# A graph-attention kernel on one core: its first four batches prepared in another order

### What is the reference?

```python
h = jnp.maximum(_layernorm(x, axis=-1), 0.0)
q, k, v = (split_heads(h @ W.T) for W in (Wq, Wk, Wv))
a = jnp.einsum('bhnd,bhmd->bhnm', q, k) * D ** -0.5 + (adj + adj)[:, None]
row_nonzero = jnp.any(a != 0, axis=-1, keepdims=True)
p = softmax(where(row_nonzero, a, -inf));  p = where(isnan(p), 0, p)
o = jnp.einsum('bhnm,bhmd->bhnd', p, v)       # heads joined again
x = x + o @ Wo.T
```

### What does the change do?

- **Loads.** SyncE issues all weight loads. Wq and Wk come in quarters of 128 columns (256 KB each, in pieces of 512 bytes), a quarter of each together, in the order in which `qk_chunk` uses them; Wv and Wo whole. Order on the queue: x of 0 and 1, quarters 0 and 1, x of 2 and 3, quarters 2 and 3, Wv, adjacency of 0 and 1, then behind a wait for the first two statistics x of 4 and 5 and Wo. ScalarE issues none.
- **High and low parts** of Wq and Wk are made quarter by quarter (128x512), so `w_high` and `w_low` count ten instead of four.
- **Four batches** instead of two are normalised in rows and transposed on TensorE (`hn` has four buffers); the way over xT begins with batch 4, and its loads for batches 2 and 3 go.
- **TensorE's beginning** is written out: twelve products of the identity with itself into bank_b, transposes of 0 and 1, chunk 0 of the first pair, transposes of 2, chunk 1, transposes of 3, chunks 2 and 3, values of 0; then steps from -1. The values of batch 0 thus stand behind all four chunks of the first pair, not behind two.
- **ScalarE** begins with one exponential of a constant, which loads its table; its casts, h_hi and saves are written out to match, and Wo is cast behind the save of v of batch 0. **VectorE** likewise; its steps begin at -4 behind the split of Wv, SyncE's at -4 behind the loads above.

The diff, cut to its core:

```diff
-        hn = [blocks[1][:, i, :, :].rearrange("p h q -> p (h q)") for i in range(2)]
+        hn = [blocks[1][:, i, :, :].rearrange("p h q -> p (h q)") for i in range(BODY)]
...
-        w_in = [sem(f"w_in{i}") for i in range(4)]
+        qk_w_in = [[sem(f"w_in_{n}{c}") for n in "qk"] for c in range(KC)]
+        v_w_in = sem("w_in_v")
+        o_w_in = sem("w_in_o")
...
+            def load_weight(i, src, cols, signal):
+                sp.dma_start(stage[i].rearrange("p (c n) -> p c n", c=KC)[:, :, cols],
+                             src.rearrange("(c p) n -> p c n", p=P)[:, :, cols]).then_inc(signal, 16)
+            def load_qk_weights(c):
+                for i, src in enumerate((wqT, wkT)):
+                    load_weight(i, src, slice(P * c, P * c + P), qk_w_in[c][i])
             load_x(Batch(0, 0))
+            load_qk_weights(0)
+            load_qk_weights(1)
             load_x(Batch(0, 2))
+            load_qk_weights(2)
+            load_qk_weights(3)
+            load_weight(2, wvT, slice(0, D), v_w_in)
+            load_adj(Batch(0, 0))
+            sp.wait_ge(stats_done, 2)
+            load_x(Batch(0, 4))
+            load_weight(3, woT, slice(0, D), o_w_in)
...
-                    if half == 0 and not (b - 1).within(B):
-                        pe.wait_ge(w_low, i + 1)
+                    if not (b - 2).within(B):
+                        pe.wait_ge(w_low, 2 * c + i + 1)
...
-            transposed_rows(Batch(0, 0))
-            transposed_rows(Batch(0, 1))
-            steps(pe, step, drain, first=-3)
+            b0, b1, b2, b3 = (Batch(0, n) for n in range(BODY))
+            pe.wait_ge(ident_set, 2)
+            for _ in range(WARMING):
+                pe.matmul(bank_b[:, 0:P], ident[:], ident[:], start=True, stop=True)
+            transposed_rows(b0)
+            transposed_rows(b1)
+            pe.wait_ge(hT_low, 2)
+            qk_chunk(b0, 0, bank_a)
+            transposed_rows(b2)
+            qk_chunk(b0, 1, bank_b)
+            transposed_rows(b3)
+            pe.wait_ge(qk_saved, 1)
+            qk_chunk(b1, 0, bank_a)
+            pe.wait_ge(qk_saved, 2)
+            qk_chunk(b1, 1, bank_b)
+            pe.wait_ge(w_low, 2 * KC + 1)
+            pe.wait_ge(hT_low, 4)
+            values(b0)
+            steps(pe, step, drain, first=-1)
...
-            def load_weight(i, src):
-                act.dma_start(stage[i].rearrange("p (c n) -> p c n", c=KC),
-                              src.rearrange("(c p) n -> p c n", p=P)).then_inc(w_in[i], 16)
-            def high_weight(i):
-                act.wait_ge(w_in[i], 16)
-                nc.scalar.copy(w_hi[i][:].rearrange("p c n -> p (c n)"), stage[i]).then_inc(w_high, 1)
+            def high_weight(i, cols, signal):
+                act.wait_ge(signal, 16)
+                nc.scalar.copy(w_hi[i][:, :, cols],
+                               stage[i].rearrange("p (c n) -> p c n", c=KC)[:, :, cols]).then_inc(w_high, 1)
+            def high_qk_weights(c):
+                for i in range(2):
+                    high_weight(i, slice(P * c, P * c + P), qk_w_in[c][i])
+            def high_output_weight():
+                high_weight(3, slice(0, D), o_w_in)
...
-            load_weight(0, wqT)
-            load_weight(1, wkT)
-            load_weight(2, wvT)
-            load_weight(3, woT)
-            first_high_hT(Batch(0, 0))
-            high_weight(0)
-            first_high_hT(Batch(0, 1))
-            high_weight(1)
-            high_weight(2)
-            steps(act, step, drain, first=-3, output_weight=high_weight)
+            b0, b1, b2, b3 = (Batch(0, n) for n in range(BODY))
+            act.wait_ge(const_set, 3)
+            nc.scalar.activation(sums[:, 0, 0:1], consts[:, 0:1], ACT.Exp)
+            high_qk_weights(0)
+            first_high_hT(b0)
+            first_high_hT(b1)
+            high_qk_weights(1)
+            high_qk_weights(2)
+            save_qk(b0, 0, bank_a)
+            first_high_hT(b2)
+            high_qk_weights(3)
+            save_qk(b0, 1, bank_b)
+            first_high_hT(b3)
+            high_weight(2, slice(0, D), v_w_in)
+            save_qk(b1, 0, bank_a)
+            save_qk(b1, 1, bank_b)
+            save_v(b0)
+            steps(act, step, drain, first=-1, output_weight=high_output_weight)
...
-            first, second = Batch(0, 0), Batch(0, 1)
-            for b in (first, second):
-                dve.wait_ge(x_in[0], 16)
-                statistics(b, range(RING))
-                dve.wait_ge(stats_done, b.count(1, 1))
-                aggregate(b)
-            norm_rows(first)
-            norm_rows(second)
-            for n in (2 - LEAD, 3 - LEAD):
-                step(Batch(0, n), range(RING))
-            low_hT(first, bank_t)
-            low_weight(0)
-            low_hT(second, bank_t)
-            low_weight(1)
-            low_weight(2)
-            steps(dve, step, drain, first=4 - LEAD, output_weight=low_weight, uses_x_ring=True)
+            def first_rows(first):
+                dve.wait_ge(x_in[first.pair_parity], 16)
+                for b in (first, first + 1):
+                    statistics(b, range(RING))
+                    dve.wait_ge(stats_done, b.count(1, 1))
+                    aggregate(b)
+                norm_rows(first)
+                norm_rows(first + 1)
+            b0, b1, b2, b3 = (Batch(0, n) for n in range(BODY))
+            first_rows(b0)
+            low_qk_weights(0)
+            low_hT(b0, bank_t)
+            low_hT(b1, bank_t)
+            low_qk_weights(1)
+            first_rows(b2)
+            low_qk_weights(2)
+            low_hT(b2, bank_t)
+            low_qk_weights(3)
+            low_hT(b3, bank_t)
+            low_weight(2, slice(0, D), 2 * KC + 1)
+            steps(dve, step, drain, first=-4, output_weight=low_output_weight, uses_x_ring=True)
```

More of the change, by code:

```diff
@@ L16 @@
 AHEAD = 5
+WARMING = 12
 DRAIN = 3
@@ L264, in step @@
                 q = t + (LEAD - 1)
-                if odd and q.within(B):
+                if odd and (t + 3).within(B) and q.within(B):
                     store_row_stats(q)
@@ L291, in step @@
                 b = t + 5
-                if odd and b.within(B):
+                if odd and (t + 3).within(B) and b.within(B):
                     if (t + 2).within(B):
@@ L305, in drain @@
                 store(t)
-            steps(sp, step, drain, first=2 - LEAD, uses_x_ring=True)
+            steps(sp, step, drain, first=-4, uses_x_ring=True)
             for i in range(BODY):
@@ L381, in transposed_rows @@
                 for k in range(KC):
-                    last = pe.transpose(bank_t[:, k, :], hn[b.parity][:, P * k:P * k + P], ident[:])
+                    last = pe.transpose(bank_t[:, k, :], hn[b.place][:, P * k:P * k + P], ident[:])
                 last.then_inc(hT_ready, 1)
@@ L393, in step @@
                 if b.within(B):
[L394 to L399 removed]
+                    pe.wait_ge(v_saved, b.count(1))
                     values(b)
@@ L571, in step @@
                     save_qk(b, 0, bank_a)
-                if (t + AHEAD).within(B):
+                if (t + 1).within(B) and (t + AHEAD).within(B):
                     high_hT(t + AHEAD)
@@ L741, in step @@
                 b = t + AHEAD
-                if (t + 3).within(B) and b.within(B):
+                if (t + 1).within(B) and b.within(B):
                     low_hT(b, xTs[:, b.place, :, :])
```

36 lines of the change are left out of this document (18 added, 18 removed).

### What does the profiler show before the change?

One profiled execution on the slowest core, in us unless ns is written; L12 is line 12 of the kernel. 1 busy time (PEld: TensorE's weight loads), 2 busy tenths in 40 slices (PEclk: granted clock), 3 DMA queues, 4 the chain that ended last, 5 costly groups with the idle time before them and its releaser, 6 DMA issues.

```text
span 1792.4 us, 55367 instructions
## 1 busy us (share of the span) xinstructions
PE 1758.1 (98%) x17464; PEld 1545.7 (86%) x17464; DVE 1445.5 (81%) x5766; ACT 1307.0 (73%) x5259; POOL 926.2 (52%) x1029
## 2 busy tenths in 40 slices
PE   6999999999999999999999999999999999999996
PEld 5888888888888888888888888888888888888884
DVE  5888888888888888888888888888888888888765
ACT  3877777777777777777777777777777777777764
POOL 3654555555455555545555555554555555455431
PEclk9999999999999999999999999999999999999999
DMA  6455555555555555555555555555555555555430
GB/s 194 125 159 142 158 160 142 153 153 143 149 157 144 150 146 154 149 141 159 149 141 153 156 142 153 156 141 149 154 147 150 144 156 149 141 159 148 123 105 34
DMA packets 194754, 261.22 MB, mean 146 GB/s; under 512 B 55312, under 2 KB 71696, under 8 KB 194704
## 3 DMA queue, kind: packets, MB, share of 16 engines
q1 hardware_dynamic: 192592, 256.40, 51.2%
q10 hardware_dynamic: 2112, 4.19, 0.6%
HBM read 95.68 MB, written 33.68 MB: 72 GB/s over the span
## 4 chain that ended last, share of the span: by engine, by line
PE 95%; ACT 1%; DMA 1%; DVE 1%; POOL 1%; issue 0%; SPq 0%; DVEq 0%; POOLq 0%
PE bank_a L318 13%; PE bank_a L317 13%; PE bank_a L319 13%; PE bank_c L317 8%; PE quad L332 8%; PE bank_o L366 7%; PE bank_b L319 7%; PE bank_b L318 7%; PE bank_b L317 7%; PE bank_c L319 6%; PE bank_c L318 6%; DMA xs<-in_x 1%; ACT pr L499 1%; DMA row_stats<-moments 0%; ACT pr L531 0%
## 5 line engine op out<-in xcount | busy, mean ns | idle before, releaser
L822 POOL TENSOR_TENSOR pr<-pr,inv_live 128x512 f32<-128x512 f32 x384 | 461.5, 1216 | 806.7 <-DVE inv_live L662 806.7
L499 ACT ACTIVATE pr<-a,negmax 128x128 f32<-128x128 f32 x2048 | 796.1, 394 | 0.0
L691 DVE CUSTOM_DVE_ANT_0 a<-quad,adj 128x128 f32<-128x128 f32 x2048 | 450.3, 284 | 0.0
L675 DVE STREAM_TRANSPOSE blocks<-pr 128x1024 f32<-128x1024 f32 x250 | 310.6, 1242 | 122.6 <-POOL pr L822 112.7
L499 ACT ACTIVATION_READ_ACCUMULATOR pr<-a,negmax 128x1 f32 x2048 | 392.6, 192 | 0.0
L700 DVE TENSOR_REDUCE absmax<-a 128x8 f32<-128x1024 f32 x256 | 311.5, 1217 | 0.0
L531 ACT ACTIVATE pr<-pr,inv_live 128x128 f32<-128x128 f32 x512 | 164.1, 391 | 115.6 <-DVE inv_live L662 115.6
L317 PE MATMUL bank_c<-w_hi_v,h_hi 128*128 128x512 f32 x512 | 215.9, 422 | 0.0
L317 PE MATMUL bank_a<-w_hi_o,o_hi 128*128 128x512 f32 x512 | 202.7, 396 | 4.6 <-DVE o_lo L641 4.6
L319 PE MATMUL bank_c<-w_hi_v,h_lo 128*128 128x512 f32 x512 | 202.4, 395 | 0.0
L318 PE MATMUL bank_a<-w_lo_o,o_hi 128*128 128x512 f32 x512 | 202.0, 395 | 0.0
(11 more groups left out here) (72 smaller groups left out, 4414.6 us busy)
## 6 DMA issues: line engine op xcount, KB each, us to landing
prT<-blocks SPq DMA_DIRECT2D x2000, 64.0 KB, 2.0
xs<-in_x SPq DMA_DIRECT2D x64, 512.0 KB, 3.8
out<-xs SPq DMA_DIRECT2D x128, 256.0 KB, 2.2
xTs<-in_xT SPq DMA_DIRECT2D x63, 512.0 KB, 3.8
spread<-row_stats SPq DMA_DIRECT2D x63, 256.0 KB, 4.3
adjs<-in_adj SPq DMA_DIRECT2D x64, 128.0 KB, 3.5
pr<-in_L_gnn_Wq ACTq DMA_DIRECT2D x1, 1024.0 KB, 8.8
a<-in_L_gnn_Wk ACTq DMA_DIRECT2D x1, 1024.0 KB, 11.1
```

What stands on the lines that cost most here:

```text
L499: last = nc.scalar.activation(pr[:, i, :], a[:, i, :], ACT.Exp, bias=negmax[:, b.parity, i:i + 1], scale=-1.0, accum_out=sums[:, b.parity, ...
L675: nc.vector.transpose(blocks[b.parity][:, :, heads, :].rearrange("p j h q -> p h j q"), pr[:, heads, :].rearrange("p h (j m) -> p h j m", ...
L691: last = nc.vector.tensor_tensor_reduce(out=a[:, i, :], in0=quad[r][:, c, :], in1=adj2[:, b.parity, :], scale=-SCALE, scalar=3.0e38, op0=A ...
L822: nc.gpsimd.tensor_tensor(pr[:, heads, :], pr[:, heads, :], inv_live[:, b.parity, heads].unsqueeze(2).to_broadcast([P, KC, N]), ALU.mult). ...
```

### How long did it take before?

| | |
|---|---|
| runs | 1794.79, 1796.08, 1797.64 us; median 1796.08 |
| profiled execution | 1794.25 us, its span 1792.4 us |
| granted clock of TensorE, mean | 0.997 |
| TensorE busy | 1758.1 us, 98% |
| VectorE, ScalarE, GpSimd busy | 81%, 73%, 52% |
| HBM over the span | 72 GB/s |

### Did it help?

Change in run time: -0.25%.

| | before | after |
|---|---|---|
| median of the runs of this comparison, us | 1795.32 (1794.56 to 1797.64) | 1791.29 (1788.21 to 1792.5) |
| ratio of the times, 95% interval | 1 | 0.9975 (0.9964 to 0.9985) |
| profiled execution, its span, us | 1794.25, 1792.4 | 1790.98, 1788.9 |
| x of batches 0 and 1 lands | 6.86 | 4.14 |
| first product of the chunks | 15.99 | 11.70 |

What follows compares the result with a forecast made beforehand. TensorE, busy without a break from 60 to 1740 us, was taken as the bound, so the third scores' time decides: 4.1 us earlier less 2.0 for the clock, 2.1 off 1794.25, gives 1792.1 us, range 1789.0 to 1795.4.

Steps and rivals of the forecast that it cites:

- Step 1: First load of x, now alone at the head of SyncE's queue: lands at 5.0 us instead of 6.86.
- X: Landing time of x of batches 0 and 1, taken as 5.0 us.
- The rival in which X stays at 6.86: Start of the queues, not competition, sets the first x landing; kernel at 1794.0 us, chance 0.07.
- Step 2: From x landing to the first chunk product: 7.97 us, so that product starts at 13.0 instead of 15.99.
- P: Start of TensorE's first chunk product, forecast at X + 7.97 = 13.0 us.
- Step 3: From first product to first biased maximum: 22.7 us instead of 24.29, so the maximum comes at 35.7.
- One sign named for wrong: A ScalarE or VectorE wait for a weight load would show the prediction wrong.
- the slower rival: Weight quarters in 512-byte pieces load slowly; at 100 GB/s the eighth is 8.3 us late, kernel 1800 us, chance 0.04.
- Step 4: From first biased maximum to third scores: 18.2 us plus 0.5 for late h_hi of batch 4; third scores at 54.4.
- the rival with a round trip of 6.53: Row statistics' store takes 6.53 us instead of 4.55, all exposed; kernel at 1794.1 us, chance 0.14.
- Step 5: Ahead of the third scores TensorE waits 5.0 us; its clock then falls to half, costing 2.0 us.
- The rival in which the clock costs nothing: Clock fall passes in TensorE's idle time, 1790.1 us; chance 0.20 shared with identity products keeping 2.4 GHz.

Runs made afterwards that it cites:

- run 1: Changed kernel without its twelve identity products at TensorE's start; 1791.15 us, ratio 0.9975 to the kernel before.
- run 3: Changed kernel with sixteen identity products filling TensorE's wait ahead of the third scores; 1792.1 us.
- run 9: Kernel before the change with identity products in TensorE's waits of the drain; 1791.44 us.
- run 7: Changed kernel with Wq and Wk loaded whole behind x of batches 0 and 1, casts and splits still in quarters; 1792.41 us.
- Run 5: Changed kernel with ScalarE's cast of Wo ahead of its save of the second qk chunk of batch 1; 1790.0 us.
- run 6: Changed kernel with ScalarE's two saves of the qk of batch 3 moved ahead in its queue in one step; 1789.57 us.
- run 2: Changed kernel with eight and five more identity products behind the transposes of batches 0 and 1; 1790.34 us.
- run 4: Changed kernel with x of batches 0 and 1 issued behind the first four weight quarters; 1795.71 us.
- run 8: Changed kernel with identity products in TensorE's waits of the drain; 1787.56 us, ratio 0.9963 to the kernel before.
- run 11: Changed kernel with identity products in prologue gaps and drain waits, and ScalarE's qk saves moved ahead in steps of batches 0 to 2; 1783.83 us, ratio 0.9942.
- run 12: Changed kernel with prologue gaps and drain filled, qk saves moved ahead, Wo cast early and statistics of batches 4 and 5 early; 1783.56 us.

### Why the prediction came out as it did

The sum was 4.1 - 2.0 = 2.1 us and the profiled execution gained 3.3, the medians 4.0, nearly twice the sum. That the time itself lies within 0.8 us of the forecast is in part luck: the sum was taken off a profiled execution of 1794.25, 1.07 us below the median that it is compared with. Its steps:

- **Step 1 missed.** X was taken as 5.0, bounds 4.55 to 5.5; it was 4.14, below both. The lower bound took 3.8 us from issue to landing, a median over loads that run beside others, for the best case; alone at the head of the queue the load took 3.39. The rival in which X stays at 6.86 is out.
- **Step 2: mechanism right, mis-sized.** P = X + 7.97 was X + 7.56. The transposes took 0.63 and 0.71 instead of 1.09 each in this execution. The identity products are not shown to be the reason: without them P was 12.18 (run 1), but 12.17 with them in run 3, where the transposes of batch 1 took 1.09. They ended at 6.87 (forecast 6.7), as the transposes of batch 0 began, and delayed nothing that shows.
- **Step 3: right by 0.4.** From P to the first maximum 23.10 (22.7). It was the wait for Wo, as named, but what held the cast of Wo before was more than its place in ScalarE's queue: the chain of that trace runs over the row statistics and x of batches 6 and 7 (run 9), and the change took both out of it. One sign named for wrong did appear: ScalarE waited 2.65 and 1.05 us for the first quarters of Wq and Wk. It had cast both by 7.18, 0.27 us before it could go on with batch 0, so this cost nothing; no later load was late, and 403 GB/s flowed at 12.0 to 16.5. The lower rate for small transfers that the Trainium skill lists (DMA: Bandwidth & Descriptors, Bandwidth) is not what these quarters showed, and with 403 GB/s the slower rival fell too. Cut into quarters they were the better choice, by the landmarks of run 7.
- **Step 4: right by 0.5.** 18.18 from there to the third scores (18.7). The 0.5 us lateness of h_hi of batch 4 was 0.39, but it added nothing: 18.18 is the 18.20 of the kernel before, without it. Run 5 confirms that the two chains are of nearly one length. The store's signal took 4.0 us (28.15 to 32.17), so the rival with a round trip of 6.53 is out.
- **Step 5: right.** A wait of 4.0 us (5.0) ahead of the third scores and a fall of the clock behind it, at a price of 2.15 us (2.0). Runs 3 and 6 show that the idle wait is the cause, in one profiled execution each, and run 6 whose wait it was. That the size came out so well is chance: in the profiled executions of runs 1, 2, 4, 5 and 7, with the same wait, the stretch took 12.3 to 12.4 instead of 13.0, a price of 1.5, and in run 8 13.2. The rival in which the clock costs nothing is out for all of these.
- **What was not in it: the drain.** The prediction took the time behind the head as fixed. It is not: 46.0 to 52.9 us from the last scores to the end over the profiled executions here. For this pair it happened to be equal (48.6 and 48.5).

Added up at the third scores: -0.86 (X) - 0.41 (P) + 0.40 - 0.52 = -1.4 against the forecast 54.4, and the trace has 52.98. So the profiled execution lay 1.1 us under the forecast, by terms that were mis-sized; the waits that decided were those that it had named.

### What carries over to other kernels?

When one prologue wait is removed, look for the second chain that ends just behind it: here 3.7 us of visible waiting were worth 0.4 us. Then ask what TensorE's clock does in the wait that is left: a wait of 4 us at the head cost 1.5 to 2.3 us after its end, and cheap products that nobody reads, put into the waits of head and drain, together with saves moved ahead in ScalarE's queue gave more than the change itself (run 11). And look at small transfers whose landing somebody waits for: one that is in flight beside megabytes of weights can give back what an earlier start gained.

### What did the runs show of the hardware?

- In the kernel after, TensorE had worked for 5.3 us on identity products and 0.6 on transposes and then stood for 2.17 us; the granted clock read 0.50 from 10.0 on, within the next transposes. It did not fall behind the single wait of 1.73 us in the kernel before, nor behind one of 3.16 us in run 9, and in the drain of run 1, whose waits of up to 2.0 us are not filled, it reads 1.00 to the end of the products. So whether and when a wait of a few us is followed by 0.50 differs from execution to execution: the scores after the third came 12.3 to 13.2 us after them in executions with the same 3.8 to 4.0 us wait.
- The stretch at 0.50 at the head ended at 15.9 in run 3 and at 16.8 in the kernel after, though both begin with the same products. The Trainium skill (TensorE: Matmul & The Clock Gate, Part 1) calls the count of slow products at a start run-variable; these two rows agree.
- The granted clock reads 1.00 in run 1 at 12.2 to 15.8, while products of 256 columns follow one another every 0.21 us there as in the stretch at 0.50, and every 0.12 later. The kernel before has the same at 16.0 to 20.0. In these traces a reading of 1.00 ahead of the first change of the column is thus not the rate of the products.
- With the waits of head and drain filled (runs 11 and 12) five executions each lie within 0.5 us of one another, where the eight of the changed kernel spread over 4.3 us.
- From issue to landing the first 512 KB of x took 3.39 us with nothing ahead of it, 5.94 with 1 MB of weight quarters ahead in the same queue (run 4), and 6.11 at the head of its own queue with the weights on another.
